# Attention and gated FFN on eight cores: how the first weights are loaded, when the residual inputs come, and how the exponentials are summed

## The diff under test

Three things are changed. The first twelve weight blocks (four each of Wq, Wk and Wv) are loaded as float32 by plain DMA of SyncE's queue into staging tiles, placed in memory that is not in use yet, and are cast by ScalarE (Wq) and VectorE (Wk, Wv); GpSimd's queue waits for the sixth of them and carries the other twelve. The residual inputs xr 0 to 2, gamma and beta are loaded at group 1 and no longer at the start. The sums of the exponentials of two steps are taken after the values of both, by four products of 32 columns each, in four parts of the array's columns; odd tiles are summed in rows 64 to 127 of p5, even ones in rows 0 to 63. At a group's end ScalarE copies the odd rows to `odds` in two pieces, VectorE adds them to the even ones, and logarithm and exponential then run on 64 rows. The semaphores are declared and cleared as the others are.

```diff
@@ -250,8 +251,13 @@
+    wspots = ([73728 + 4096 * i for i in range(6)] + [102400 + 4096 * i for i in range(3)]
+              + [118784 + 4096 * i for i in range(3)])
+    wst = [at("wst%d" % i, [128, D], F32, wspots[i]) for i in range(12)]
     inv = at("inv", [128, 512], BF16, 210944)
     sqb = at("sqb", [128, 4, 512], BF16, 211968)
+    odds = at("odds", [128, 256], F32, 216064)
@@ -299,10 +305,20 @@
     def onesw(pr):
-        return cb[:, 295 - pr:359 - pr]
+        return cb[:, 295 - pr:327 - pr]
+    def wblock(b):
+        if b < 8:
+            return (wq if b < 4 else wk)[:, b % 4, :, :].rearrange("p a b -> p (a b)")
+        return wv[:, 0, 2 * (b - 8):2 * (b - 8) + 2, :].rearrange("p a b -> p (a b)")
+    def odd_cols(g, k):
+        return slice(128 if k == 0 and ntiles(g) == 4 else 256 * k, 256 * k + 256)
@@ -416,14 +433,21 @@
                     w = wq if kind == "q" else wk
-                    if lo == 0 and g <= 0 and chunk_of(g, kind, i) == 0:
+                    if lo == 0 and g < 0:
+                        if kind == "q":
+                            pe.wait_ge(S.wca, i + 1)
+                        else:
+                            pe.wait_ge(S.wcd, i + 1)
+                    elif lo == 0 and g == 0 and chunk_of(g, kind, i) == 0:
                         pe.wait_ge(d_w[i + (8 if kind == "k" else 0)], 16)
                     half, t = divmod(i, 4)
-                    if lo == 0 and g <= 0 and chunk_of(g, kind, i) == 0:
+                    if lo == 0 and g < 0:
+                        pe.wait_ge(S.wcd, 8)
+                    elif lo == 0 and g == 0 and chunk_of(g, kind, i) == 0:
                         for j in range(4):
@@ -504,12 +528,20 @@
                               skip_group_check=True)
-                for h in range(2):
-                    r = slice(64 * h, 64 * h + 64)
-                    last = pe.matmul(p5[r, off:off + w], onesw(pr), pb[t % NPB][:, h, 0:w],
-                                     start=(pr == 0 and tau == 0), stop=(pr == 7 and end),
-                                     tile_position=(0, 64 * h), skip_group_check=True)
-                last.then_inc(S.av, 1)
+            def sums(m):
+                for odd in (1, 0):
+                    t = 2 * m + odd
+                    g, pr, tau = TILE_OF[t]
+                    w, off = width(g, tau)
+                    for h in range(2):
+                        c = 64 * odd + 32 * h
+                        last = pe.matmul(p5[c:c + 32, off:off + w], onesw(pr), pb[t % NPB][:, h, 0:w],
+                                         start=(pr == 0 and tau == odd),
+                                         stop=(pr == 7 and tau >= ntiles(g) - 2),
+                                         tile_position=(0, c), skip_group_check=True)
+                last.then_inc(S.av, 2)
@@ -523,13 +555,15 @@
                         values(step - 1)
+                        sums(step // 2 - 1)
             for t in range(NSTEP - 2, NSTEP):
                 values(t)
+            sums(NDUO - 1)
             for c in range(NCH):
                     if c == 0:
-                        pe.wait_ge(d_w[hc], 48)
+                        pe.wait_ge(d_w[hc], 32 if hc % 8 < 4 else 48)
                     if n("gate") > 2:
@@ -563,6 +597,7 @@
             v.wait_ge(S.d_cf, 16)
+            v.memset(inv[64:128, :], 0.0).then_inc(S.iz, 1)
@@ -722,8 +757,18 @@
             z_of(0, 3)
+            def cast(b):
+                v.wait_ge(d_ws[b], 16)
+                v.tensor_copy(wblock(b), wst[b][:]).then_inc(S.wcd, 1)
                 after(-1, kind, i)
+                if (kind, i) == ("t", 3):
+                    for b in range(4, 8):
+                        cast(b)
+                elif (kind, i) == ("nq", 0):
+                    for b in range(8, 12):
+                        cast(b)
             v.wait_ge(S.d_cb, 16)
@@ -732,6 +777,15 @@
                         v.tensor_copy(an[:, aent(g, pr), :], p4[:]).then_inc(S.anc, 1)
+                        if pr == 7:
+                            if g == 0:
+                                v.wait_ge(S.iz, 1)
+                            for k, rows_k in enumerate((slice(64, 128), slice(0, 64))):
+                                cols = odd_cols(g, k)
+                                v.wait_ge(S.odd, 2 * g + k + 1)
+                                v.tensor_tensor(p5[0:64, cols], p5[0:64, cols],
+                                                odds[rows_k, cols.start - 256 * k:256],
+                                                ALU.add).then_inc(S.tot, 1)
                 for t in (2 * m - 2, 2 * m - 1):
@@ -837,6 +891,9 @@
                 r1_of(0, i)
+            for b in range(4):
+                a.wait_ge(d_ws[b], 16)
+                a.activation(wblock(b), wst[b][:], ACT.Copy).then_inc(S.wca, 1)
             for kind, i in ended(-1, 0):
@@ -844,11 +901,16 @@
                     a.wait_ge(S.av, t + 1)
-                    a.activation(p5[:], p5[:], ACT.Ln).then_inc(S.sln, 1)
+                    for k, rows_k in enumerate((slice(64, 128), slice(0, 64))):
+                        cols = odd_cols(g, k)
+                        a.activation(odds[rows_k, cols.start - 256 * k:256], p5[64:128, cols],
+                                     ACT.Copy).then_inc(S.odd, 1)
+                    a.wait_ge(S.tot, 2 * (g + 1))
+                    a.activation(p5[0:64, :], p5[0:64, :], ACT.Ln).then_inc(S.sln, 1)
                     a.wait_ge(S.sln, g + 1)
                         a.wait_ge(S.fmm, GROUP_NO[g, "b", 7])
-                    a.activation(inv[:], p5[:], ACT.Exp, scale=-1.0).then_inc(S.inv, 1)
+                    a.activation(inv[0:64, :], p5[0:64, :], ACT.Exp, scale=-1.0).then_inc(S.inv, 1)
                 for step in (2 * m, 2 * m + 1):
@@ -888,15 +950,14 @@
-            g_.wait_ge(d_x0[1], 16)
-            for half in range(2):
-                for i in range(4 * half, 4 * half + 4):
-                    g_.dma_start(heads_of(wq, i), dwq[i, :, :]).then_inc(d_w[i], 16)
-                for i in range(4 * half, 4 * half + 4):
-                    g_.dma_start(heads_of(wk, i), dwk[i, :, :]).then_inc(d_w[8 + i], 16)
-                for i in range(4):
-                    g_.dma_start(wv[:, half, 2 * i:2 * i + 2, :].rearrange("p a b -> p (a b)"),
-                                 dwv[4 * half + i, :, :]).then_inc(d_w[16 + 4 * half + i], 16)
+            g_.wait_ge(d_ws[WEIGHTS_BEHIND], 16)
+            for i in range(4, 8):
+                g_.dma_start(heads_of(wq, i), dwq[i, :, :]).then_inc(d_w[i], 16)
+            for i in range(4, 8):
+                g_.dma_start(heads_of(wk, i), dwk[i, :, :]).then_inc(d_w[8 + i], 16)
+            for i in range(4):
+                g_.dma_start(wv[:, 1, 2 * i:2 * i + 2, :].rearrange("p a b -> p (a b)"),
+                             dwv[4 + i, :, :]).then_inc(d_w[20 + i], 16)
             g_.dma_start(cb[:, 360:1384], dcb[:, 360:1384]).then_inc(S.d_ce, 16)
@@ -985,12 +1046,12 @@
-            load_x(4)
-            y.wait_ge(S.zd, 4)
-            for t in range(3):
-                load_xr(t)
-            for k in range(2):
-                y.dma_start((gam, bet)[k][:], dgb[:, D * k:D * k + D]).then_inc(S.d_gb, 16)
+            for b in range(12):
+                if b == 8:
+                    load_x(4)
+                src = (dwq, dwk, dwv)[b // 4]
+                y.dma_start(wst[b][:], src[b % 4, :, :]).then_inc(d_ws[b], 16)
@@ -1007,6 +1068,11 @@
             for g in range(-1, NCH):
+                if g == 1:
+                    for t in range(3):
+                        load_xr(t)
+                    for k in range(2):
+                        y.dma_start((gam, bet)[k][:], dgb[:, D * k:D * k + D]).then_inc(S.d_gb, 16)
                 if g == NCH - 1:
@@ -1093,7 +1159,7 @@
         cbv[pr, 360 + 128 * pr:424 + 128 * pr] = 1.0
-        cbv[64 + pr, 424 + 128 * pr:488 + 128 * pr] = 1.0
+        cbv[32 + pr, 424 + 128 * pr:488 + 128 * pr] = 1.0
     m["cb"] = cbv
```

More of the change, by code:

```diff
@@ L26 @@
 NPB = 4
+WEIGHTS_BEHIND = 5
 FILL = [(x[:-1], int(x[-1])) for x in """q4 q5 q6 q7 b0 k4 nq1 k5 b1 k6 b2 k7 b3 v4 nk1 v5 s1 v6 b4 v7 b5
@@ L57 @@
 TAIL_ACT = {5: "f0", 8: "g0 f1", 11: "g1 f2", 14: "g2 f3", 17: "g3"}
-SEMS = """d_cf d_gb d_cb d_ce d_xin d_xr0 d_xr1 d_xr2 d_x1s0 d_x1s1 d_x1s2 d_z2s d_wo d_zi0 d_zi1
-d_wd0 d_wd1 d_wd2 d_xf0 d_xf1 d_xf2 d_o0 d_o1 d_o2 ex sc av mk anc sln inv fmm fed fea sq bnd st1
+SEMS = """d_cf d_gb d_cb d_ce d_xin d_xr0 d_xr1 d_xr2 d_x1s0 d_x1s1 d_x1s2 d_z2s wca wcd d_wo d_zi0 d_zi1
+d_wd0 d_wd1 d_wd2 d_xf0 d_xf1 d_xf2 d_o0 d_o1 d_o2 ex sc av mk anc odd tot iz sln inv fmm fed fea sq bnd st1
 rln r1 zd st3 r3 xb vs vx st2 r2 z2d tev gmm umm silu hm dmm oadd""".split()
@@ L349, in build_program @@
         d_w = [ent(nc.semaphore("d_w%d" % i)) for i in range(24)]
+        d_ws = [ent(nc.semaphore("d_ws%d" % i)) for i in range(12)]
         d_x0 = [ent(nc.semaphore("d_x0_%d" % i)) for i in range(4)]
@@ L357, in build_program @@
```

(2 more changed lines are left out.)

## The computation

```python
x = L0_attn_x                                   # 16 x 2048 x 1024, float32
# attention block: 16 heads of 64 columns, causal
z = layernorm(x)
q, k, v = z @ Wq, z @ Wk, z @ Wv                # per head
attn = softmax(causal(q @ k.T / 8))
y = z + heads(attn @ v) @ Wo
x = x + layernorm(y, eps=1e-3) * gamma + beta
# FFN block: w_gate, w_up, w_down are integers of -127..127, scaled by 1/127
z = layernorm(x)
x = x + (silu(z @ w_gate.T) * (z @ w_up.T)) @ w_down.T
```

## Baseline

| | |
|---|---|
| time, median of 3 runs | 2106.14 us (2105.42 to 2147.17) |
| profiled execution, time | 2105.94 us |
| its span, slowest core | 2104.4 us (cores 2098.4 to 2104.4) |
| TensorE busy (PE) | 1966.2 us, 93% of the span |
| VectorE busy (DVE) | 812.7 us, 39% |
| ScalarE busy (ACT) | 838.0 us, 40% |
| GpSimd busy (POOL) | 283.9 us, 13% |
| chain that ended last | PE 82%, issue 5%, ACT 5%, DVE 4%, DMA 2% |

### Profiler output for the unedited kernel

One profiled execution on the slowest core, in us unless ns is written; L12 is line 12 of the kernel. 1 busy time (PEld: TensorE's weight loads), 2 busy tenths in 40 slices (PEclk: granted clock), 3 DMA queues, 4 the chain that ended last, 5 costly groups with the idle time before them and its releaser, 6 DMA issues.

```text
span 2104.4 us, 36671 instructions; the slowest of 8 cores (2098.4 to 2104.4 us)
## 1 busy us (share of the span) xinstructions
PE 1966.2 (93%) x13088; PEld 892.9 (42%) x13088; DVE 812.7 (39%) x1360; ACT 838.0 (40%) x1177; POOL 283.9 (13%) x270
## 2 busy tenths in 40 slices
PE   4899999998988989999889999999999999999999
PEld 2444444443444444443334444444444444444444
DVE  3345637436557573642556312112121211212211
ACT  1466676776735667678763211010110101011010
POOL 5121213103123121331322000000000000000000
PEclk9999999999999999999999999999999999999999
DMA  9610302101103030143973520201102020110201
GB/s 191 118 31 22 111 21 71 62 12 61 64 28 118 24 111 11 46 111 56 151 160 80 121 71 6 95 1 65 36 24 77 6 95 1 55 46 6 85 1 50
DMA packets 61948, 131.76 MB, mean 63 GB/s; under 512 B 6864, under 2 KB 23504, under 8 KB 61776
## 3 DMA queue, kind: packets, MB, share of 16 engines
q1 hardware_dynamic: 46512, 101.80, 14.9%
q0 software_dynamic: 15264, 27.62, 8.3%
HBM read 115.07 MB, written 41.94 MB: 75 GB/s over the span
## 4 chain that ended last, share of the span: by engine, by line
PE 82%; issue 5%; ACT 5%; DVE 4%; DMA 2%; POOL 1%; ACTq 0%; DVEq 0%; SPq 0%; POOLq 0%
PE p L404 18%; PE s L536 16%; PE p L557 16%; PE s L542 16%; PE s L481 6%; PE p L504 5%; PE p L509 4%; ACT pb L863 4%; DMA wv_s<-wv 1%; DVE small L568 1%; PE p L464 1%; DVE pb L741 1%; DVE yb L635 1%; DVE yb L666 1%; PE p L446 0%
## 5 line engine op out<-in xcount | busy, mean ns | idle before, releaser
L863 ACT ACTIVATE pb<-s,small 128x1024 bf16<-128x1024 f32 (+3 forms) x640 | 593.8, 984 | 232.2 <-PE s L481 231.3
L875 ACT ACTIVATE sg<-s 128x512 f32<-128x512 f32 x192 | 114.6, 597 | 833.3 <-PE s L536 833.2
L536 PE MATMUL s<-z2t,fw 128*128 128x512 bf16 x1536 | 362.9, 379 | 0.0
L542 PE MATMUL s<-z2t,fw 128*128 128x512 bf16 x1536 | 362.8, 379 | 0.0
L557 PE MATMUL p<-fw,hb 128*128 128x512 bf16 x1536 | 332.8, 379 | 0.0
L767 DVE TENSOR_TENSOR hb<-sg,s 128x512 bf16<-128x512 f32 x192 | 132.0, 688 | 495.7 <-PE s L542 476.7
L504 PE MATMUL p<-pb,vb 128*64 128x512 bf16 (+3 forms) x1280 | 226.3, 352 | 29.8 <-DVE pb L741 17.2
L481 PE MATMUL s<-qb,kb 64*128 64x512 bf16 (+3 forms) x1280 | 191.8, 352 | 41.8 <-ACT pb L863 36.7
L557 PEld LDWEIGHTS p<-fw,hb 128*128 128x128 bf16 x1536 | 150.3, 98 | 181.2
L542 PEld LDWEIGHTS s<-z2t,fw 128*128 128x128 bf16 x1536 | 150.3, 98 | 181.2
L536 PEld LDWEIGHTS s<-z2t,fw 128*128 128x128 bf16 x1536 | 149.7, 98 | 181.9 <-issue 2.5
(11 more groups left out here) (61 smaller groups left out, 1267.6 us busy)
## 6 DMA issues: line engine op xcount, KB each, us to landing
xr<-x SPq DMA_DIRECT2D x67, 512.0 KB, 3.9
x<-xr SPq DMA_DIRECT2D x32, 512.0 KB, 2.8
o<-xr SPq DMA_DIRECT2D x32, 512.0 KB, 2.7
xin<-x SPq DMA_DIRECT2D x29, 512.0 KB, 3.7
z<-z2b SPq DMA_DIRECT2D x32, 256.0 KB, 2.2
zi<-z SPq DMA_DIRECT2D x128, 64.0 KB, 3.2
fw<-wg POOLq DMA_DIRECT2D x24, 256.0 KB, 15.0
fw<-wu POOLq DMA_DIRECT2D x24, 256.0 KB, 17.4
```

The costliest lines, as they stand in the source:

```text
L536: last = pe.matmul(gbank[hc % 2], wg[hc][:, 128 * dc:128 * dc + 128], z2t[c % 2][:, dc, :], start=(dc == 0), stop=(dc == 7))
L542: last = pe.matmul(ubank[hc % 2], wu[hc][:, 128 * dc:128 * dc + 128], z2t[c % 2][:, dc, :], start=(dc == 0), stop=(dc == 7))
L863: a.activation(pb[step % NPB][:, :, 0:w], spair[step % 2][:, :, 0:w], ACT.Exp, bias=bias[g % 2][:, pr:pr + 1], scale=0.125).then_inc(S.ex, 1)
L875: a.activation(sg[hc % 2][:], gbank[hc % 2], ACT.Silu, scale=1.0 / 127.0).then_inc(S.silu, 1)
```

## Measured

Change in run time: +0.29%.

The changed kernel is slower by 0.3%: the ratio of its runs to those of the kernel before is 1.0029, with a 95% interval of 1.0019 to 1.0039, which is 4 to 8 us of 2106; the changed kernel took about 2112 us. In the profiled execution the cores took 2104.1 to 2110.3 us (2098.4 to 2104.4 before), and their median rose from 2102.0 to 2105.6 us. Nearly all of it arises in the attention part: from the first FFN product to the end the median core took 1018.1 us before and 1018.5 after.

A forecast was written before the change was run, and what follows sets the result against it. The prediction took TensorE to bound the attention part. It summed 35 us from passes plus 7 us at the start minus 10 us for group ends to 32 us faster: 2074 us, range 2048 to 2098.

The forecast's parts named there:

- Each full pair of steps loses one pass of 0.21 us: Attention part, sums of the exponentials: four sums share one TensorE pass, so 54.6 us of passes go in all.
- 65% of the passes reach the time: Attention part: of the 54.6 us of passes removed, 35 us were counted as won, the rest lost to longer TensorE waits.
- 10 us for the ends of the groups: Ahead of the logarithm at each group's end: copies, additions and hand-overs cost 1.5 us, 10 us in seven groups.
- 7 us at the start, by weights that come earlier: Kernel start: loads queued right behind x bring Wv some 7 us earlier, against TensorE's 7.2 us wait for it.
- The strongest way to the other side: Sums and group ends: four weight loads do not hide under one pass, passes win nothing, 15 us lost: 2121 us.

## Afterwards

### Why the prediction was wrong

2074 us were predicted, 32 us faster, with a range of 2048 to 2098. The kernel came out 0.3% (about 6 us) slower. The main cause: the narrow sums start late. In two kernels that differ in the width of the sums and in hardly anything else (both leave out the odd tiles' sums and the additions at a group's end), products of 32 columns start 97 ns later in each pair of steps than products of 64, and the cores take 17.5 us longer (2094.2 against 2076.7 us). This and the longer end of a group, 10.1 us by the changed kernel without its copies and additions, use up what the passes give, 25.7 us by the kernel before without every second tile's sums. By median cores, -25.7 for the passes, +17.5 for the width, +1.3 for four products instead of two and +10.1 for the group's end make +3.2; the +0.4 that is left to the +3.6 measured (2102.0 to 2105.6 us; the slowest core, +5.9) lies between the two kernels that differ in the loads and in the place of the sums, and is no larger than the noise. The steps were measured along one chain of kernels, each against the next, so they must add up, and that they do is no proof of its own.

- **"Each full pair of steps loses one pass of 0.21 us", 54.6 us in all.** This step failed: it put nothing for the change from products of 64 columns to products of 32. The four sums do share a pass, they start within 10 ns of each other. But a full pair of steps lost 0.10 us, and a pair of 256 and 128 columns, whose second pass was short anyway, became 59 ns longer. The net is 18.7 us by the starts, not 54.6. The example that I leaned on, four products of 32 columns in 0.40 us at 35.65 us, came after 0.30 us in which TensorE had waited for GpSimd, so the gap ahead of them could not be seen. The Trainium skill states the rule ("TensorEngine Tiling (Array Packing)", section Tiling Modes, Key Properties): to change the tiling mode, and not just the tile, drains TensorE. The trace agrees in kind, with 97 ns between products of 64 and of 32 columns and none between values and sums of 64.
- **65% of the passes reach the time.** Too high. With the odd tiles' sums left out, the same 54.6 us of passes with no change of width, the kernel gained 25.7 us, 47%; the width took 34 us of TensorE and 17.5 of the time, 51%. The mechanism was the right one: with those sums left out TensorE's wait for exponentials rose from 36.6 to 50.8 us and that for masks from 17.2 to 23.0. At that share the 18.7 us that were left of the passes are worth about 9, less than the 10.1 us of the groups' ends. Even so a change that only took away the passes would have landed at about 2080 us, and with the groups' ends at about 2090, inside the range; it was the gap that made the difference.
- **10 us for the ends of the groups (two copies and two additions, 1.5 us in each of seven).** Right. ScalarE's next exponential after a group comes 1.42 us later behind its work on the sums (2.66 against 1.24 us), and the difference between the traces grows by 1.6 to 1.8 us at each of seven groups; without the copies and additions the kernel took 10.1 us less. That the total agrees so well is in part luck: the first of the delays is caught up almost whole, and some of the 10.1 may be clock.
- **7 us at the start, by weights that come earlier.** Wrong. The first exponential came 1.5 us earlier, and with the new loads alone the span did not get shorter (2102.2 to 2103.4 us; over all executions 2103.3 against 2101.4). Wv did come in time. But GpSimd's queue, which also squares queries and keys for the norms, now waits for the sixth block before it issues its transfers; it reached the squares at about 37 us instead of 30, and TensorE waited 5.3 to 8.1 us for them where it had waited 0.3. I priced the loads and did not look at what else stands behind the moved wait in the same queue.
- **The strongest way to the other side.** It let the passes win nothing and came closer in time (2121 us against about 2112 measured) than the forecast, but for another reason than the real one. It held that four weight loads do not hide under one pass; two products of 32 columns start just as late (529 ns) as four. And the row it rested on, four products in 0.62 us at 53.45 us, was read without its clock: from 53.4 to 54.1 us the granted clock of that core was 0.50.

Part of the loss may be clock. On core 3 the clock fell to its lower level 1.8 us after the new wait at a group's end. By the profiled executions the median core spent 37 us of its span on the lower level before, 50 in the changed kernel and 44 in that without the copies and additions. Half of such a difference is the most that it can cost (an estimate): 6 us of the way from before to after, 3 of the 10.1 us of the groups' ends. Between the kernels with sums of 32 and of 64 columns it is 45 against 43 us, at most 1 of the 17.5. No run holds the clock fixed.

### What to carry to other kernels

Before you pack narrow products of TensorE into one pass, look at the tile shapes of their neighbours: count a gap (here 0.10 us, the time of some 240 columns at full clock) for each change of shape that is new, and set it against the columns that are saved (here 512 in a full pair of steps, and only 128 in the narrowest, which became slower). Where ScalarE is busy about 80% of the time beside TensorE, take half of the saving and not all (47% and 51% here). And when a wait is moved in an engine's queue, list what else that engine does behind it.

### What the hardware showed that I had not expected

- From products of 128x64 tiles to products of 128x32 tiles 97 ns pass beyond the time that the former stream, whether two or four of the latter follow. The weight loads of the latter (0.10 us) start with the products, and not a pass (0.21 us) ahead as they do between products of the same shape. The same gap, about 0.1 us, stands in the kernel before between sums (128x64) and scores (64x128): 0.32 us from the last pair of sums at 401.22 us to the scores at 401.54, for a pass of 0.21.
- Four products of 32 columns that read four different halves of tiles start within 10 ns of each other, and the pair of steps took 862 ns with four of them against 855 with two.
- The same ten products took 1.27 us at the full clock and 2.35 across a stretch with a granted clock of 0.52, right behind idle times of 1.19 and 0.61 us.
